# A graph layer over sorted edges: tiles of 128 consecutive edges with target bands of 16 columns, even and odd tiles in two halves of the partitions

### Which function is being tuned?

```python
h = jnp.maximum(_layernorm(x, axis=-1), 0.0)
# graph layer, one head:
hn = h @ Wn.T + bn                    # 6250 x 256
e = edge_attr @ We.T + be             # 206250 x 256
xj = hn[src]
a = leaky_relu(sum((xj + e) * attn, axis=-1), 0.01)
m = segment_max(a, dst); a = exp(a - m[dst])
a = a / (segment_sum(a, dst)[dst] + 1e-16)
out = relu(segment_sum(xj * a[..., None], dst))
return x + out
```

### What was edited?

A tile now holds 128 consecutive edges. Tile j's targets are compared with a band of 16 columns that starts at column 4j of the window, so that the work on scores is 16 wide instead of 64. The maxima of the 60 columns are taken through an access pattern over four bands each, with masked tiles beside the twelve. The weights buffers are zeroed once, and the exponentials, now in one instruction, write 16 of each tile's 64 columns. Even tiles are multiplied into partitions 0 to 63 of `t_node`, odd ones into 64 to 127, and a matrix of two stacked identities adds the halves in the transposition. The attributes of a chunk are read as 128 rows of 512 bytes for each tile, instead of 6 KB for each partition. The count of edges inside goes by the band and takes further passes over `dst_loc`; the second pass still uses all 64 columns.

```diff
+STEP = 4
+BAND = 16
+BEFORE = 16
+AHEAD = 53
...
+                nc.gpsimd.iota(band_sb[:], pattern=[[STEP, TILES], [1, BAND]], base=0, channel_multiplier=0,
+                               allow_small_or_imprecise_dtypes=True)
...
+                nc.vector.tensor_tensor(both_halves[:], ident[:, 0:WINDOW], ident[:, WINDOW:P], ALU.add)
...
+                nc.vector.tensor_copy(band, band_sb[:])
...
+        EDGE = BAND // STEP - 1
+        banded = chunk_sb("banded", [P, TILES + 2 * EDGE, BAND])
+        in_band = banded[:, EDGE:EDGE + TILES, :]
+        per_step = strided(banded[:], EDGE * STEP, [BAND, TILES + EDGE], [1, STEP], [BAND - STEP, EDGE + 1])
...
-            nc.vector.tensor_tensor(masked[:, t:, :], per_node(node_iota, t), per_tile(dst_here, t),
+            nc.vector.tensor_tensor(in_band[:, t:, :], band[:, t:, :], per_tile(dst_here, t, BAND),
                                     ALU.not_equal).then_inc(differs, 1)
...
-            nc.vector.scalar_tensor_tensor(masked[:, t:, :], masked[:, t:, :], MASKED, per_tile(score[:, t:], t),
+            nc.vector.scalar_tensor_tensor(in_band[:, t:, :], in_band[:, t:, :], MASKED, per_tile(score[:, t:], t, BAND),
                                            ALU.mult, ALU.add).then_inc(masked_ready, 1)
...
-            nc.vector.tensor_reduce(tile_max[:, 0:WINDOW], masked[:, t:, :].rearrange("p j n -> p n j"),
+            nc.vector.tensor_reduce(tile_max[:, 0:STEP * (TILES + EDGE)].rearrange("p (q b) -> p q b", b=STEP),
+                                    per_step, AX.X, ALU.max).then_inc(tile_max_ready, 1)
...
-            for part in halves(t):
-                nc.vector.tensor_tensor(masked[:, part, :], masked[:, part, :],
-                                        per_node(new_max, part.start, part.stop), ALU.subtract).then_inc(shifted, 1)
...
+                nc.vector.tensor_tensor(in_band[:, t:, :], in_band[:, t:, :],
+                                        strided(new_max, STEP * t, [STEP, TILES - t], [1, BAND]),
+                                        ALU.subtract).then_inc(shifted, 1)
...
-            for half, part in enumerate(halves(t)):
-                pe.wait_ge(weights_ready, 2 * c + half + 1)
-                for j in range(part.start, part.stop):
-                    mm = pe.matmul(t_node[0:WINDOW, :], weights[:, s, j, :], rows[:, s, j, 0:D + 1],
-                                   start=(j == t), stop=(j == TILES - 1))
+            pe.wait_ge(weights_ready, c + 1)
+            for j in range(t, TILES):
+                half = (j % 2) * WINDOW
+                mm = pe.matmul(t_node[half:half + WINDOW, :], weights[:, s, j, :], rows[:, s, j, 0:D + 1],
+                               start=(j - t < 2), stop=(j >= TILES - 2))
...
-                mm = pe.transpose(t_sums[:, h, :], node_sums[:, h * P:(h + 1) * P], ident[:])
+                mm = pe.matmul(t_sums[:, h, :], node_sums[:, h * P:(h + 1) * P], both_halves[:], start=True, stop=True)
...
-                nc.scalar.activation(weights[:, s, part, :], masked[:, part, :], ACT.Exp).then_inc(weights_ready, 1)
...
+                here = strided(weights[:, s, t:, :], STEP * t, [WINDOW + STEP, TILES - t], [1, BAND])
+                nc.scalar.activation(here, in_band[:, t:, :], ACT.Exp).then_inc(weights_ready, 1)
...
-                    sp.dma_start(attr[:, s, t:, :], edges.rearrange("(p j) k -> p j k", p=P)).then_inc(attr_in[s], 16)
+                    sp.dma_start(attr[:, s, t:, :], edges.rearrange("(j p) k -> p j k", p=P)).then_inc(attr_in[s], 16)
...
+                nc.vector.memset(banded[:], MASKED).then_inc(blanked, 1)
+                nc.vector.memset(weights[:], 0.0).then_inc(zeroed, 1)
                 dve.wait_ge(dst_in, 16)
-                nc.vector.tensor_copy(dst_loc[:], dst_i[:]).then_inc(dst_float, 1)
+                nc.vector.tensor_scalar(dst_loc[:], dst_i[:], float(BEFORE), None, ALU.add).then_inc(dst_float, 1)
...
-                nc.vector.scalar_tensor_tensor(in_flag, dst_loc[:], WINDOW - 0.5, in_flag, ALU.is_lt, ALU.mult
+                steps = strided(band, 0, [0, NCH], [BAND, TILES])
+                nc.vector.tensor_tensor(dst_by_chunk, dst_by_chunk, steps, ALU.subtract).then_inc(counted, 1)
+                dve.wait_ge(counted, 4)
+                nc.vector.scalar_tensor_tensor(in_flag, dst_loc[:], BAND - 0.5, in_flag, ALU.is_lt, ALU.mult
                                                ).then_inc(counted, 1)
-                dve.wait_ge(counted, 4)
+                dve.wait_ge(counted, 5)
+                nc.vector.scalar_tensor_tensor(in_flag, dst_loc[:], -0.5, in_flag, ALU.is_gt, ALU.mult
+                                               ).then_inc(counted, 1)
+                dve.wait_ge(counted, 6)
+                nc.vector.tensor_tensor(dst_by_chunk, dst_by_chunk, steps, ALU.add).then_inc(counted, 1)
                 nc.vector.tensor_reduce(in_count[:], in_flag, AX.X, ALU.add).then_inc(counted, 1)
...
-        edge = chunk_start(c, E) + np.arange(P)[:, None] * (TILES - t) + np.arange(TILES - t)
+        edge = chunk_start(c, E) + np.arange(P)[:, None] + np.arange(TILES - t) * P
```

More of the change, by code:

```diff
@@ L34 @@
 WINDOW = 64
+STEP = 4
+BAND = 16
+BEFORE = 16
+AHEAD = 53
+NOWHERE = -1000
 CHUNK = TILES * P
@@ L122, in gnn_layer @@
         iota_sb = sb("iota_sb", [P, WINDOW])
+        band_sb = sb("band_sb", [P, TILES, BAND])
+        both_halves = sb("both_halves", [P, WINDOW])
         wn_sb = sb("wn_sb", [P, H, D])
@@ L139, in gnn_layer @@
         tile_max = sb("tile_max", [P, P])
+        loc_left = sb("loc_left", [P, TILES])
         node_sums = sb("node_sums", [P, (H + 1) * P])
@@ L156, in gnn_layer @@
         t_node = ps("t_node", [P, D + 1])
-        t_sums = ps("t_sums", [P, H + 1, P])
+        t_sums = ps("t_sums", [P, H + 1, WINDOW])
         t_out = [ps(f"t_out{s}", [P, 512]) for s in range(SLOTS)]
@@ L166, in gnn_layer, with strided @@
         score = beside[:, DE + 2 * WINDOW:DE + 2 * WINDOW + TILES]
+        at = DE + 2 * WINDOW + TILES
+        band = beside[:, at:at + TILES * BAND].rearrange("p (j k) -> p j k", k=BAND)
+        def strided(ap, start, *dims):
+            return bass.AP(ap.tensor, ap.offset + start, [list(ap.ap[0]), *[list(d) for d in dims]])
         t_setup = [t_out[0], t_out[1]]
@@ L213, in gnn_layer @@
         shifted = sem("shifted")
+        blanked = sem("blanked")
+        zeroed = sem("zeroed")
         decay_ready = sem("decay_ready")
@@ L231, in stand, with per_tile @@
             eng.sem_inc(passed, 1)
-        def per_tile(ap, t):
-            return ap.unsqueeze(2).to_broadcast([P, TILES - t, WINDOW])
+        def per_tile(ap, t, width=WINDOW):
+            return ap.unsqueeze(2).to_broadcast([P, TILES - t, width])
         def per_node(ap, t, end=TILES):
@@ L316, in _ @@
                 nc.gpsimd.memset(node_sums[:], 0.0)
-                nc.gpsimd.memset(tile_max[:], 0.0)
+                nc.gpsimd.memset(tile_max[:], MASKED)
                 for s in range(SLOTS):
@@ L320, in _ @@
                 plain = (LAST - 1) * SLOTS
-                nc.gpsimd.iota(finished_below[:, 0:plain], pattern=[[P, LAST - 1], [0, SLOTS]], base=0,
+                nc.gpsimd.iota(finished_below[:, 0:plain], pattern=[[P, LAST - 1], [0, SLOTS]], base=BEFORE,
                                channel_multiplier=0, allow_small_or_imprecise_dtypes=True)
                 for turn, blocks in finish_in.items():
-                    nc.gpsimd.memset(finished_below[:, turn * SLOTS:(turn + 1) * SLOTS], float((blocks[-1][0] + 1) * P))
+                    nc.gpsimd.memset(finished_below[:, turn * SLOTS:(turn + 1) * SLOTS], float((blocks[-1][0] + 1) * P + BEFORE))
                 nc.gpsimd.iota(iota_sb[:], pattern=[[1, WINDOW]], base=0, channel_multiplier=0,
+                               allow_small_or_imprecise_dtypes=True)
+                nc.gpsimd.iota(band_sb[:], pattern=[[STEP, TILES], [1, BAND]], base=0, channel_multiplier=0,
                                allow_small_or_imprecise_dtypes=True)
@@ L499, in take_sums @@
                 stand(dve)
-            nc.vector.tensor_copy(sums_here[s][:], sums[:, :, bass.ds(b * P, P)]).then_inc(f.taken, 1)
+            nc.vector.tensor_copy(sums_here[s][:], sums[:, :, bass.ds(b * P + BEFORE, P)]).then_inc(f.taken, 1)
         def project(pe, f, m, before, s, turn, b, n):
@@ L569, in mask, with compare_all, mask_all @@
                 dve.wait_ge(maxT_ready, c)
-            nc.vector.tensor_reduce(tile_max[:, 0:WINDOW], masked[:, t:, :].rearrange("p j n -> p n j"),
+            nc.vector.tensor_reduce(tile_max[:, 0:STEP * (TILES + EDGE)].rearrange("p (q b) -> p q b", b=STEP),
+                                    per_step, AX.X, ALU.max).then_inc(tile_max_ready, 1)
+        def compare_all(dve, dst_here):
+            nc.vector.tensor_tensor(masked[:], per_node(node_iota, 0), per_tile(dst_here, 0),
+                                    ALU.not_equal).then_inc(differs, 1)
+        def mask_all(dve, c, chunks):
```

(97 more changed lines are left out.)

### What did one profiled run look like?

The page is one execution under the profiler, slowest core; times in us unless marked ns, Lnnn a source line. Parts: engine busy times, 40 slices in busy tenths (PEclk is TensorE's granted clock), DMA queues, the critical chain, the costliest instruction groups (busy, mean ns, idle before and its releaser), DMA issues.

```text
span 2154.5 us, 23536 instructions
## 1 busy us (share of the span) xinstructions
PE 1303.8 (61%) x4344; PEld 755.7 (35%) x4344; DVE 1319.7 (61%) x5552; ACT 270.8 (13%) x784; POOL 1552.7 (72%) x1637
## 2 busy tenths in 40 slices
PE   0036665666666666666666666666566665666666
PEld 0023333333333333333333333333333333333333
DVE  8357656565665656656566565665656556565665
ACT  2201111111111111111111111111111111111111
POOL 4077777777777777777777777777777777777773
PEclk8567777767777777777777777777776777767787
DMA  3365555555555555555555555555555555555553
GB/s 131 124 204 152 172 158 177 159 170 171 158 177 157 172 167 162 176 158 172 163 166 175 158 172 159 170 174 161 172 158 171 171 162 172 157 172 167 167 168 84
DMA packets 133502, 351.99 MB, mean 163 GB/s; under 512 B 49221, under 2 KB 62490, under 8 KB 132732
## 3 DMA queue, kind: packets, MB, share of 16 engines
q0 software_dynamic: 77376, 217.99, 36.1%
q1 hardware_dynamic: 41566, 114.88, 15.5%
q10 hardware_dynamic: 14540, 18.90, 2.5%
HBM read 338.65 MB, written 13.00 MB: 163 GB/s over the span
## 4 chain that ended last, share of the span: by engine, by line
POOL 41%; issue 20%; PE 18%; DVE 8%; DMA 6%; ACT 1%; DVEq 0%; POOLq 0%; ACTq 0%
POOL rows L714 41%; PE t_node L634 16%; DMA rows<-row_table,src_idx 6%; DVE masked L565 2%; DVE attr L542 2%; DVE masked L595 1%; ACT weights L653 1%; PE t_maxB L627 1%; DVE max_diag L580 1%; DVE beside L592 1%; DVE chunk_max L576 0%; DVE score_sum L551 0%; DVE beside L553 0%; PE t_out L508 0%; DVE attr_dot L542 0%
## 5 line engine op out<-in xcount | busy, mean ns | idle before, releaser
L714 POOL DMA_INDIRECT rows<-row_table,src_idx x1612 | 1527.7, 948 | 573.6 <-issue 567.8
L634 PE MATMUL t_node<-rows,weights 128*64 128x257 f32 x3224 | 1020.8, 491 | 212.9 <-ACT weights L653 212.9
L634 PEld LDWEIGHTS t_node<-rows,weights 128*64 128x64 f32 x3224 | 562.5, 180 | 634.0 <-issue 266.5
L551 DVE TENSOR_TENSOR score_sum<-attr_dot,rows 128x12 f32<-128x12 f32 x135 | 24.2, 179 | 611.1 <-DMA rows<-row_table,src_idx 611.1
L542 DVE CUSTOM_DVE_ANT_0 attr<-attr,beside 128x128 f32<-128x128 f32 x1612 | 363.0, 279 | 0.0
L620 PE MATMUL t_maxT<-ident,tile_max 128*128 128x128 f32 x135 | 52.5, 389 | 440.5 <-DVE tile_max L570 431.8
L653 ACT ACTIVATE weights<-masked 128x384 f32<-128x384 f32 x270 | 132.9, 521 | 859.6 <-DVE masked L595 859.6
L570 DVE TENSOR_REDUCE tile_max<-masked 128x64 f32<-128x768 f32 x135 | 193.3, 1432 | 4.7
L620 PEld LDWEIGHTS t_maxT<-ident,tile_max 128*128 128x128 f32 x135 | 21.1, 157 | 498.6 <-DVE tile_max L570 489.0
L664 ACT COPY node_sums<-t_node 64x256 f32<-64x256 f32 x135 | 49.4, 366 | 933.2 <-PE t_node L634 933.2
L595 DVE TENSOR_TENSOR masked<-masked,beside 128x384 f32<-128x384 f32 x270 | 137.1, 548 | 4.7
(11 more groups left out here) (71 smaller groups left out, 554.1 us busy)
## 6 DMA issues: line engine op xcount, KB each, us to landing
attr<-in_edge_attr SPq DMA_DIRECT2D x134, 768.0 KB, 4.6
rows<-row_table,src_idx POOLq DMA_INDIRECT x1612, 2.8
x_here<-in_x ACTq DMA_DIRECT2D x48, 128.0 KB, 4.1
out<-gained ACTq DMA_DIRECT2D x45, 128.0 KB, 2.8
row_table<-t_rows ACTq DMA_DIRECT2D x3, 1031.2 KB
x_rows<-in_x SPq DMA_DIRECT2D x3, 1000.0 KB
row_table<-t_rows ACTq DMA_DIRECT2D x3, 902.3 KB
x_rows<-in_x SPq DMA_DIRECT2D x3, 875.0 KB
```

Source lines behind the costliest of these rows:

```text
L634: mm = pe.matmul(t_node[0:WINDOW, :], weights[:, s, j, :], rows[:, s, j, 0:D + 1], start=(j == t), stop=(j == TILES - 1))
L714: pool.indirect_dma_start(rows[:, s, j, :], None, table, bass.IndirectOffsetOnAxis(ap=src_idx[:, s, j:j + 1], axis=0)).then_inc(rows_in[s] ...
```

### How fast was the old version?

| | before |
|---|---|
| time, median of 3 | 2154.89 us |
| profiled execution, span | 2154.5 us |
| TensorE matmul busy | 1303.8 us (61%) |
| TensorE weight load busy | 755.7 us (35%) |
| VectorE busy | 1319.7 us (61%) |
| ScalarE busy | 270.8 us (13%) |
| GpSimd busy | 1552.7 us (72%) |
| DMA, mean over the span | 163 GB/s |
| VectorE waiting for gathered rows | 611.1 us in 134 waits |
| granted TensorE clock, 200 to 2100 us | 0.74 |

### What did the forecast say?

The prediction took GpSimd's issue of row gathers to bound the kernel. From 2154.9 us it added 3.5 us at the start and took off 5.5 us at the end: about 2153 us, range 2147.5 to 2159.

### Faster or slower?

Change in run time: +0.36%.

The changed kernel takes 2163.11 us (median of six runs, 2162.46 to 2164.12) against 2154.90 us before in the same comparison: ratio 1.0036, 95% interval 1.0025 to 1.0047. It is 8.2 us slower, though every engine but GpSimd has less to do.

The account below looks back on a forecast made before the run.

Parts of the forecast that it names:

- no change: Whole kernel: forecast 2153 us beside 2154.9 us before; within 0.2% given 0.53, faster 0.28, slower 0.19.
- GpSimd's issue of gathers bounds the kernel at 1.25 us each: Whole kernel: 1612 gathers of 0.948 us, each behind 0.30 us of issue, about 15.0 us for a chunk of twelve.
- the narrower VectorE work is off the path for 134 of 135 chunks: All chunks but one: saving several microseconds of VectorE work in each was to leave the time alone, gathers being unchanged.
- three more passes over 128x1620 stall GpSimd for some 3 us: Start, edge count: three added VectorE passes in SBUF and two fills were to stall GpSimd about 3 us more.
- 0.5 us more of setup: Start: 0.5 us for setup, which with the GpSimd stalls made the start's term plus 3.5 us.
- The tail shortens by some 5.5 us: End: middle between 2.8 us (multiplies keep their length) and about 8 us (partition halves overlap on TensorE).
- the 2.2 us earlier that were forecast: Tail: with shorter reduction, mask, subtraction and exponential, the first multiply was to start some 2.2 us earlier.
- the reduction, put at 0.45 us: Tail: the 1.43 us reduction was to become about 0.45 us at the same rate.
- the 512-byte pieces delay the gathers and the added passes stall GpSimd throughout: Slower case, about 2165 us: small edge-row pieces delay gathers' descriptors; added passes and fills stall GpSimd their whole length.

### Why was the prediction wrong?

The main cause: two VectorE instructions, the addition of x to a finished block (once in three chunks) and the multiplication of the sums by their decay (once a chunk), read both operands from SBUF. GpSimd issues the gathers of table rows back to back, one every 1.25 us, and that sets the time. When one of the two instructions runs across the start of a gather, that gather is held until it is nearly over. The faster VectorE chain moved the addition, and many of the multiplications, from the middle of the gathers to their starts. Later than 200 us into the span, 74 gathers of the changed kernel became longer, by 9.77 us together, where the kernel before had none. With both second operands taken from PSUM (x and the decay then left out of the result), at the same places and lengths, no gather later than 200 us was long, and the kernel took 2154.5 us instead of 2163.1 us, which is inside the predicted range.

The prediction gave 2153 us with a range of 2147.5 to 2159 and called it no change. The kernel took 2163.1 us, 1.0036 times as long as before (1.0025 to 1.0047): a slowdown, and outside the range. Point by point:

1. *GpSimd's issue of gathers bounds the kernel at 1.25 us each.* Right. Between first and last gather the changed kernel spends 2027.45 us, before it 2017.49 us; the gaps of 0.30 us did not change, and VectorE waited 959.4 us for rows instead of 611.1 us.

2. *So the narrower VectorE work is off the path for 134 of 135 chunks.* This is the step that failed. The amount of the work is off the path; its place is not, since a VectorE instruction with two SBUF operands holds a gather that starts behind it. Doing the band reduction twice in the changed kernel, by which what follows comes 0.49 us later in a chunk, gave 2155.5 us. In the kernel before, an unused reduction over four tiles in each chunk cost 1.5 us (ratio 1.0006, 0.9997 to 1.0016, not clear of noise), and one over five tiles, 0.1 us longer, 9.6 us (1.0044, 1.0027 to 1.0060). The Trainium skill, SBUF — State Buffer, section Who interferes with whom, says that a VectorE instruction with two SBUF inputs contends with a GpSimd instruction that reads SBUF, and one with at most one SBUF input and no two-port mode does not. The traces agree: 1.06 us beside the addition with x in SBUF, 0.95 us beside the same addition with a PSUM operand.

3. *At the start, three more passes over 128x1620 stall GpSimd for some 3 us.* The mechanism was right and is the very one of point 2: before the change, such a pass had stretched a gather from 0.95 to 2.60 us. The term was mis-sized: the long gathers of the first 200 us cost 4.22 us beyond their usual 0.945 us each, instead of 3.57 us, so 0.65 us more. Two of the three passes read their second operand from PSUM, and the gathers beside them took 0.95 and 0.94 us. The prediction saw this stall at the start and did not ask which other VectorE instructions have two SBUF operands.

4. *0.5 us more of setup.* Not seen. The first gather of the profiled executions starts at 107.19 us after the change and at 108.62 us before it. In the two kernels that were made from the kernel before by an unused reduction alone, whose setup is unchanged, it starts at 107.97 and 107.43 us, so that it varies by more than the term from one execution to the next.

5. *The tail shortens by some 5.5 us.* Mis-sized: it shortened by 1.8 us (from 28.4 to 26.6 us, counted from the start of the last gather). The halves did overlap on TensorE: the two multiplies fell from 8.2 and 7.1 us to 4.3 and 4.9 us. The second began 4.9 us after its scores were added up instead of 6.9 us, near the 2.2 us earlier that were forecast (though the reduction, put at 0.45 us, took 0.57 us), and was 2.2 us shorter. Against that stand 0.8 us, by which its rows came later behind the last gather of their chunk (3.6 us after its start instead of 2.8 us), and 1.6 us behind that multiply, where six matmuls in place of three transpositions are one visible part (1.54 us instead of 0.55 us in the last chunk). The 512-byte pieces are not why the rows came later: with the 6 KB pieces put back alone it was 4.1 us. The cause stays open. That the two halves overlap agrees with the Trainium skill, TensorEngine Tiling (Array Packing), Key Properties, by which different tiles of the array load weights and multiply in parallel.

6. *It ends slower if the 512-byte pieces delay the gathers and the added passes stall GpSimd throughout.* It named a time near the one measured, 2165 us, for the wrong reason. With the 6 KB pieces put back alone the kernel took 2163.8 us, and 75 gathers stayed long; the added passes cost 0.65 us. That the time came near is luck.

The sum as measured, between the two profiled executions: +10.0 us from the start of the first gather to that of the last (9.4 us of it later than 200 us into the span, about 0.6 us earlier), -1.8 us in the tail, -1.4 us ahead of the first gather; 6.7 us of span (2161.2 instead of 2154.5 us). The medians lie 8.2 us apart, as much as the first two terms make. That the 1.4 us belong to the one execution profiled before the change, and not to the change, fits the spread under point 4, but is not shown.

### What carries over to other kernels?

Where GpSimd's issue of indirect DMAs sets the time, look for VectorE instructions that read two SBUF operands (and conversions like the one below), and see where they begin against the gathers. Here moving one operand to PSUM took the hold away, and moving the instruction to another place did too. In such a kernel a change to an engine that waits can cost time or give it back through its place alone, so compare the mean of the bounding instruction before and after, and its long ones, not only busy shares. A difference of a few tenths of a per cent that stays when a suspected part of the change is undone can be such a coincidence.

### What was not expected of the hardware?

How narrow the place is. An addition or multiplication with two SBUF operands held a gather only if it was still running 0.13 us behind the gather's start, and the gather then grew by the time from there to the instruction's end: the 0.42 us addition cost 0.03 us when begun 0.26 us before the gather, 0.14 us at 0.16 us and 0.22 us at 0.07 us, and nothing when begun 0.3 us into it. Begun 0.03 us before a gather's start or later, the multiplications of the changed kernel cost the gather nothing either; those begun 0.03 us before took 0.42 us themselves instead of 0.36 us. A gather took 1.81 us beside a pass of 1.84 us that had begun 0.85 us earlier; the next gather, begun 1.09 us into a pass with an operand in PSUM, took 0.95 us.

The fill of 128x2304 in SBUF (1.98 us) began 0.01 us before the first gather of the changed kernel, which took 1.10 us, as long as the first gather before the change.

Two SBUF operands were not needed in every case. At the start of the kernel before, the conversion of `dst` from int32 to f32, which reads one SBUF tensor, held a gather by 0.39 us (timeline, the two rows alone):

```profile
112.01 1.04 DVE L765 CAST dst_loc<-dst_i 128x1620 f32<-128x1620 int32 x1 [19.04 <-DMA dst_i<-in_dst_slots]
...
112.53 1.33 POOL L714 DMA_INDIRECT rows<-row_table,src_idx  x1 [0.30 <-issue]
```

In the changed kernel the conversion, now with an addition in it, held one by 0.51 us. The copies of the sums (128x384, 0.55 us), which also read one SBUF tensor, held none, though one began 0.28 us before a gather and ended 0.26 us into it. No run tests what tells the two apart; the conversion took 1.04 us for 1620 columns, for which the count's passes took 1.84 us.
